# A second feed-forward's input rounding moved into the attention ahead of it, shared among three engines, and a gate folded earlier at the start

## What was changed

1. The rounding of feed-forward 1's input leaves feed-forward 1 and takes place in attention 1, one sequence (128x256 elements) at a time. VectorE takes the block maxima and the exponent step, ScalarE the excess step, GpSimd everything else: the scale, its reciprocal by a power of -1, the product, and four steps that round and scale back. The two last sequences' GpSimd work comes after the loop over sequences, and VectorE's exponent step of the last one stands ahead of the three last norm stages.
2. In feed-forward 1 the first products no longer wait for a rounded input, and its turns hold the hidden values' work alone.
3. In the start phase the loads are counted in three semaphores, so TensorE's first transposes wait for the constants only; group 1 is normalised before the gate is folded; the first queries, keys and values are made before group 1 is turned and before the first gate columns; small tables are made later.

```diff
@@ phase_pre0 @@
             x_v = x.rearrange("(t p) c -> p t c", p=P)
-            sp.dma_start(cst[:], consts.rearrange("p (i n) -> p i n", n=P)).then_inc(S.w_in, 16)
+            sp.dma_start(cst[:], consts.rearrange("p (i n) -> p i n", n=P)).then_inc(S.cst_in, 16)
             for g in range(NG):
                 if g == 2:
-                    sp.wait_ge(S.w_in, 16 * N_LOADS)
+                    sp.wait_ge(S.mat_in, 16 * N_MORE)
                 sp.dma_start(S.x_all[:, now(g), :], x_v[:, now(g), :]).then_inc(S.x_in[g], 16)
...
+            sf = Steps(dve, steps_fold)
+
             def fold_gate():
 
+                dve.wait_ge(gate_done, 1)
+                dve.tensor_copy(S.gcol[:], p_gate[:, 0, :]).then_inc(gcol_ready, 1)
+                dve.wait_ge(S.mat_in, 16 * N_MORE)
+                dve.tensor_tensor(S.gshift[:], p_gate[:, 1, :], S.gb_row[:], ALU.add)
+                dve.tensor_copy(S.wo_g[:, 0:D], S.m("wo")).then_inc(wo_ready, 1)
+                dve.wait_ge(fold_done, 1)
+                dve.tensor_copy(S.wo_g[:, D:ROW], p_wo[:, 0, :]).then_inc(wo_ready, 1)
+                dve.tensor_copy(S.xbias_g[:], p_wo[:, 1, :]).then_inc(bias_ready, 1)
+                dve.wait_ge(v_folded, 1)
+                dve.tensor_tensor(S.row[:, ROWI["b_o"], :], S.row[:, ROWI["b_o"], :], p_fold[:, 0:D], ALU.add
+                                  ).then_inc(row_ready, 1)
+                dve.wait_ge(bias_ready, 1)
+                sf.mark(dve.tensor_tensor(S.xbias_g[:], S.xbias_g[:], p_fold[:, D:ROW], ALU.add))
+
+            def small_tables():
+
+                dve.memset(S.ks[1][:], 1.0).then_inc(ks_set, 1)
                 dve.wait_ge(exp_ready, 1)
-                sf = Steps(dve, steps_fold)
-                dve.tensor_scalar(gw[:], S.gw_sb[:], S.v("ln2_g"), None, ALU.mult).then_inc(gate_scaled, 1)
                 sf.link(dve.tensor_scalar(lna[:, 1:2], lna[:, 0:1], 1.0, None, ALU.add))
                 dve.reciprocal(lna[:, 2:3], lna[:, 1:2]).then_inc(base_ready, 1)
                 dve.tensor_copy(S.before_b[:], S.more[:, MORE["before"]:MORE["before"] + P])
-                dve.tensor_copy(S.wo_g[:, 0:D], S.m("wo")).then_inc(wo_ready, 1)
-                dve.wait_ge(gate_done, 1)
-                dve.tensor_copy(S.gcol[:], p_gate[:, 0, :]).then_inc(gcol_ready, 1)
-                dve.tensor_tensor(S.gshift[:], p_gate[:, 1, :], S.gb_row[:], ALU.add).then_inc(shift_ready, 1)
-                dve.wait_ge(fold_done, 1)
-                dve.tensor_copy(S.wo_g[:, D:ROW], p_gate[:, 2, :]).then_inc(wo_ready, 1)
-                dve.tensor_copy(S.xbias_g[:], p_gate[:, 3, :]).then_inc(bias_ready, 1)
-                dve.wait_ge(v_folded, 1)
-                dve.wait_ge(bias_ready, 1)
-                sf.mark(dve.tensor_tensor(S.xbias_g[:], S.xbias_g[:], p_fold[:, D:ROW], ALU.add))
-                dve.tensor_tensor(S.row[:, ROWI["b_o"], :], S.row[:, ROWI["b_o"], :], p_fold[:, 0:D], ALU.add
-                                  ).then_inc(row_ready, 1)
-                sf.sync()
 
...
-            for u in range(2):
-                dve.memset(S.ks[u][:], 1.0).then_inc(ks_set, 1)
+            dve.memset(S.ks[0][:], 1.0).then_inc(ks_set, 1)
             statistics(0)
             statistics(1)
             normalised(0)
+            dve.wait_ge(S.w_in, 16 * N_FIRST)
+            dve.tensor_scalar(gw[:], S.gw_sb[:], S.v("ln2_g"), None, ALU.mult).then_inc(gate_scaled, 1)
+            normalised(1)
             fold_gate()
-            for t in range(NG + 1):
+            statistics(2)
+            for t in range(1, NG + 1):
                 if t + 1 < NG:
                     normalised(t + 1)
                 if t + 2 < NG:
                     statistics(t + 2)
+                if t == 1:
+                    small_tables()
                 if t >= 1:
                     keep_gates(t - 1)
...
-            act.dma_start(S.mat[:], mats).then_inc(S.w_in, 16)
-            act.dma_start(S.row[:], bcast(rows, len(ROWS_BC) * D)).then_inc(S.w_in, 16)
-            act.dma_start(S.gb_row[:], bcast(gate_b, E)).then_inc(S.w_in, 16)
-            act.dma_start(S.b1_rows[:], b1v).then_inc(S.w_in, 16)
+            act.dma_start(S.mat[:], mats).then_inc(S.mat_in, 16)
+            act.dma_start(S.row[:], bcast(rows, len(ROWS_BC) * D)).then_inc(S.mat_in, 16)
+            act.dma_start(S.gb_row[:], bcast(gate_b, E)).then_inc(S.mat_in, 16)
+            act.dma_start(S.b1_rows[:], b1v).then_inc(S.mat_in, 16)
             for i in range(3):
-                act.dma_start(b2_in[i * E:(i + 1) * E, :], b2).then_inc(S.w_in, 16)
-            act.wait_ge(S.w_in, 16 * N_LOADS)
-            act.activation(lna[:, 0:1], S.v("log_a"), ACT.Exp, scale=-1.0).then_inc(exp_ready, 1)
+                act.dma_start(b2_in[i * E:(i + 1) * E, :], b2).then_inc(S.mat_in, 16)
             sa = Steps(act, steps_act)
             second_norm(0)
+            act.wait_ge(S.w_in, 16 * N_FIRST)
             turned(0)
+            act.activation(lna[:, 0:1], S.v("log_a"), ACT.Exp, scale=-1.0).then_inc(exp_ready, 1)
+            act.wait_ge(S.cst_in, 16)
             sa.mark(act.mul(S.hb_r[:], S.v("b_r"), 0.5))
             sa.mark(act.mul(S.hb_i[:], S.v("b_i"), 0.5))
...
-            pe.wait_ge(S.w_in, 16 * N_LOADS)
+            pe.wait_ge(S.cst_in, 16)
             turn_x(0)
+            pe.wait_ge(S.w_in, 16 * N_FIRST)
             pe.wait_ge(gate_scaled, 1)
             pe.matmul(p_gate[:, 0, :], S.more[:, MORE["centre_d"]:MORE["centre_d"] + P], gw[:], start=True, stop=True)
             pe.matmul(p_gate[:, 1, :], S.v("ln2_b").broadcast_to([P, P]), S.gw_sb[:], start=True, stop=True
                       ).then_inc(gate_done, 1)
             pe.wait_ge(gcol_ready, 1)
-            pe.wait_ge(shift_ready, 1)
-            pe.matmul(p_gate[:, 2, :], S.more[:, MORE["wo_t"]:MORE["wo_t"] + P], S.gcol[:], start=True, stop=True)
-            pe.matmul(p_gate[:, 3, :], S.v("b_o").broadcast_to([P, P]), S.gcol[:], start=True, stop=True
+            pe.matmul(p_wo[:, 0, :], S.more[:, MORE["wo_t"]:MORE["wo_t"] + P], S.gcol[:], start=True, stop=True)
+            pe.matmul(p_wo[:, 1, :], S.v("b_o").broadcast_to([P, P]), S.gcol[:], start=True, stop=True
                       ).then_inc(fold_done, 1)
             turn_h(0)
+            pe.wait_ge(S.mat_in, 16 * N_MORE)
             pe.wait_ge(wo_ready, 2)
-            pe.wait_ge(bias_ready, 1)
             pe.matmul(p_fold, S.v("b_v").broadcast_to([P, P]), S.wo_g[:], start=True, stop=True).then_inc(v_folded, 1)
-            for t in range(NG):
+            qkv(0)
+            turn_x(1)
+            turn_h(1)
+            gate_columns(0)
+            for t in range(1, NG):
                 if t + 1 < NG:
                     turn_x(t + 1)
                     turn_h(t + 1)
                 if t == 1:
-                    pe.wait_ge(row_ready, 1)
+                    pe.wait_ge(steps_fold, 1)
...
@@ phase_attention @@
-            NX = GROUP // BLK
-            xw, xm = sb("xw", [P, GROUP]), sb("xm", [P, GROUP])
-            amax_x, inv_x = sb("amax_x", [P, NX]), sb("inv_x", [P, NX])
-            steps_x = sem("steps_x")
+            NX = 2 * D // BLK
+            xw, xm = sb("xw", [P, 2 * D]), sb("xm", [P, 2 * D])
+            amax_x, inv_x = sb("amax_x", [P, NB, NX]), sb("inv_x", [P, NX])
+            minus_one, rounder = sb("minus_one", [P, NX]), sb("rounder", [P, 1])
+            steps_x, x_largest, x_scaled, x_split, x_cut = (
+                sem(n) for n in ("steps_x", "x_largest", "x_scaled", "x_split", "x_cut"))
         block = ctx.enter_context(nc.Block())
...
+            def source(c):
+
+                return S.y_all[:, 2 * c:2 * c + 2, :].rearrange("p n c -> p (n c)")
+
+            def scaled_input(c):
+
+                amax = amax_x[:, c, :]
+                pool.wait_ge(x_largest, c + 1)
+                sx.link(pool.tensor_scalar(amax, amax, 1.0 / 6.0, 1e-12, ALU.mult, ALU.max))
+                sx.link(pool.tensor_tensor(inv_x[:], amax, minus_one[:], ALU.pow))
+                sx.link(pool.tensor_scalar(inv_x[:], inv_x[:], 1.0 - 2.0 ** -24, None, ALU.mult))
+                pool.tensor_tensor(by_block(xw[:]), by_block(source(c)), bc_last(inv_x, NX, BLK), ALU.mult
+                                   ).then_inc(x_scaled, 1)
+
+            def rounded_input(c):
+
+                pool.wait_ge(x_cut, c + 1)
+                sx.link(pool.tensor_tensor(xm[:], xm[:], rounder[:].broadcast_to([P, 2 * D]), ALU.add))
+                sx.link(pool.tensor_tensor(xw[:], xw[:], xm[:], ALU.add))
+                sx.link(pool.tensor_tensor(xw[:], xw[:], xm[:], ALU.subtract))
+                sx.mark(fp4_value(pool, xw[:], NX, amax_x[:, c, :], source(c)))
+                sx.sync()
+
+            if layer == 1:
+                sx = Steps(pool, steps_x)
+                sx.mark(pool.memset(minus_one[:], -1.0))
+                sx.mark(pool.memset(rounder[:], ROUNDER))
             pool.sem_inc(steps_split, 2)
```

(122 more changed lines are left out.)

## The computation

```python
x = L0_attn_x                                  # (16, 256, 128)
xn = layernorm(x)
s = recurrence(xn)                             # layer 0, sequence part
g = silu(attention_and_experts(xn))            # layer 0: attention, 8 experts, best two by a gate
x = x + s * g
xn = layernorm(x)                              # layer 1
s = L1_attention(xn)                           # 16 heads of 8, k and q normalised
g = silu(L1_ffn(xn))
return x + s * g

def fp4_quant_dequant(x):                      # blocks of 16 along the last dimension
    scale = maximum(max(abs(xb), axis=-1) / 6.0, 1e-12)
    idx = searchsorted(_MID, abs(xb / scale))
    return _GRID[idx] * sign(xb) * scale

def fp4_linear(x, w):
    return fp4_quant_dequant(x) @ fp4_quant_dequant(w).T

def L1_ffn(x, w_gate, w_up, w_down):           # 128 -> 352 -> 128
    h = silu(fp4_linear(x, w_gate)) * fp4_linear(x, w_up)
    return fp4_linear(h, w_down)
```

## Baseline

| What | us |
|---|---|
| median of 3 runs (lowest, highest) | 1034.98 (1031.14, 1039.38) |
| the profiled execution's own time | 1035.91 |
| its span | 1034.1 |
| VectorE busy in the span | 806.5 (78%) |
| TensorE busy in the span | 808.6 (78%) |
| GpSimd busy in the span | 395.1 (38%) |
| last projection of attention 1 read by VectorE (`s_all` from `bank`) | at 886.28 |
| first TensorE work of feed-forward 1 | at 887.67 |
| VectorE exponent step of the input, 128x512, mean of 7 | 0.43 |
| GpSimd two-operand step on 128x512 (`o` from `z` and `s_all`), mean of 7 | 1.36 |

### One profiled run, no edit

How to read it: one execution, slowest core, us unless ns; L and a number is a source line. 1 busy time by engine, 2 the same in 40 slices (tenths; PEclk the granted TensorE clock), 3 DMA queues, 4 the chain that set the end, 5 groups by cost and what they waited for, 6 DMA issues and landing times. The chain is left out here.

```text
span 1034.1 us, 23133 instructions
## 1 busy us (share of the span) xinstructions
PE 808.6 (78%) x6866; PEld 475.2 (46%) x6866; DVE 806.5 (78%) x1749; ACT 611.8 (59%) x1270; POOL 395.1 (38%) x684
## 2 busy tenths in 40 slices
PE   4878899999826788888885555659999999676776
PEld 3633333333315667667774223313333333355555
DVE  6758899999774445455663899879999997799984
ACT  3856677777633455666653488747777777333342
POOL 6852333334414666566662133231112111022331
PEclk9978999999956899999998666659999999888885
DMA  4791422222002433333342145532222220000001
GB/s 138 242 309 49 147 78 75 77 77 82 21 6 80 133 123 122 117 123 109 123 137 86 58 162 168 158 123 77 69 66 76 65 70 26 0 1 21 21 11 30
DMA packets 114716, 94.52 MB, mean 91 GB/s; under 512 B 10783, under 2 KB 102714, under 8 KB 114512
## 3 DMA queue, kind: packets, MB, share of 16 engines
q1 hardware_dynamic: 109104, 83.31, 25.9%
q0 software_dynamic: 4608, 8.93, 2.9%
q10 hardware_dynamic: 928, 1.32, 0.4%
HBM read 59.18 MB, written 34.08 MB: 90 GB/s over the span
## 5 line engine op out<-in xcount | busy, mean ns | idle before, releaser
L1186 ACT ACTIVATE pr<-score 128x512 f32<-128x512 f32 x512 | 279.2, 600 | 110.3 <-PE score L1254 110.0
L390 DVE TENSOR_REDUCE neg_max<-bank 128x2 f32<-128x512 f32 x480 | 303.3, 683 | 7.5 <-PE bank L374 6.2
L1254 PE MATMUL score<-qs,ks 51*128 51x256 bf16 x1024 | 179.0, 277 | 13.8 <-DVEq L1154 5.2
L374 PE MATMUL bank<-ks,qs 48*128 48x256 bf16 x960 | 168.2, 278 | 0.0
L1272 PE MATMUL p_o<-pr,vs 128*18 128x256 f32 x2048 | 163.7, 390 | 0.6 <-ACT pr L1186 0.6
L1254 PEld LDWEIGHTS score<-qs,ks 51*128 51x128 bf16 x1024 | 64.8, 95 | 155.4 <-DVE neg_max L390 48.9
L399 POOL TENSOR_TENSOR max_parts<-neg_max,one 128x16 bf16<-128x16 f32 x64 | 14.2, 221 | 269.3 <-DVE neg_max L390 259.9
L1453 POOL DMA_INDIRECT y_scratch<-y_all,to_i x72 | 80.5, 1119 | 61.9 <-DVE y_all L1539 51.6
L1654 ACT ACTIVATE hid<-p_ha,b_slot 128x128 f32<-128x128 f32 x144 | 44.8, 363 | 95.4 <-PE p_hd L1765 67.0
L1447 POOL DMA_INDIRECT y_all<-hn_scratch,token_i x72 | 74.2, 1031 | 50.8 <-DVEq L1520 29.2
L1539 DVE COPY y_all<-p_y 128x128 f32<-128x128 f32 x72 | 20.8, 289 | 86.5 <-PE p_y L1776 46.4
(11 more groups left out here) (324 smaller groups left out, 1633.6 us busy)
## 6 DMA issues: line engine op xcount, KB each, us to landing
w_now<-w_dram SPq DMA_DIRECT2D x72, 256.0 KB
ks<-k_scratch SPq DMA_DIRECT2D x128, 96.0 KB, 2.2
qs<-q_scratch SPq DMA_DIRECT2D x128, 96.0 KB, 2.3
k_scratch<-parts SPq DMA_DIRECT2D x16, 384.0 KB, 2.8
q_scratch<-parts SPq DMA_DIRECT2D x16, 384.0 KB, 3.0
k_scratch<-parts SPq DMA_DIRECT2D x16, 256.0 KB, 2.3
q_scratch<-parts SPq DMA_DIRECT2D x16, 256.0 KB, 2.8
both<-y_scratch SPq DMA_DIRECT2D x8, 512.0 KB, 3.9
```

Source lines behind the costliest of these rows:

```text
L374: return pe.matmul(bk[:, qt * L:(qt + 1) * L], S.qs[u][rows, place(h), qt * P:(qt + 1) * P], S.ks[u][rows, place(h), :], start=True, stop= ...
L390: return dve.tensor_reduce(S.neg_max[:, h // (H // 2), :, col:col + 1], bk[:].rearrange("p (q t) -> p q t", t=L), AX.X, ALU.max, negate=True)
L1186: act.activation(pr[s % N_PR][:, 2 * k:2 * k + 2, :], score[k][:], ACT.Exp, scale=SCALE).then_inc(exp_done, 1)
L1254: scored = pe.matmul(score[k][:, j, :], ks[u][rows, place(h), kt * P:(kt + 1) * P], qs[u][rows, place(h), :], start=True, stop=True)
```

## Measured

New time over old: 1.013, so slower.

The changed kernel took 1049.11 us (median of 10 runs, 1045.23 to 1053.54) against 1035.02 us (1031.14 to 1039.38) for the kernel before on the same chip: ratio 1.013, 95% interval 1.0105 to 1.0156. The forecast was 1025.5 us, 1015 to 1037. On another chip, later, the same pair measured 1041.43 against 1031.30 us, ratio 1.0095, interval 1.0065 to 1.0125. The change made the kernel slower by about one per cent. The profiled execution took 1040.61 us, its span 1038.8 us.

What follows compares the result with a forecast made beforehand. VectorE and the loop through TensorE were taken to set the pace where the rounding leaves, and a nearly always busy VectorE the second attention's period. 1035 - 21 + 9 + 5 - 2.5 = about 1025.5 us, range 1015 to 1037.

Steps and rivals of the forecast that it cites:

- GpSimd was said to have room: Second attention: GpSimd, busy under 3 of 13 us, has room for its 7 us, but not at the end.
- the strongest way to end slower: Second attention: GpSimd's rounding delays next maxima split 1.5 us a sequence, feed-forward saves only 12; about 1046 us; over 1% slower: 0.09.
- VectorE's new steps: Second attention: half a reduction and half an exponent step lengthen the period some 0.6 us a sequence, +9 us over 14 to 15.
- The end of the attention: Second attention's end: last sequence's scaling starts late and VectorE's last norm stages stand behind it, +5 us before the feed-forward.
- The feed-forward: Feed-forward without input rounding: seven turns of 12.0 to 12.7 us, TensorE keeping full granted clock, about 21 us saved.
- The start: Start phase: the new order brings the second group forward by about 2.5 us, most of which should last.

## Looking back

### Why the prediction was wrong

The main cause of the slower kernel is the place of GpSimd's four rounding steps in its own queue. They are released by ScalarE's step after the seventh of a sequence's eight pairs of exponentials and hold the queue for 3.1 us (from 739.69 to 742.76 in the sequence shown below), and the split of the second half's maxima, which TensorE needs next, stands behind them. With these four steps alone left out, a sequence of the second attention took 11.9 us instead of 13.7 and the kernel 1013.6 us against 1032.0 for the kernel before; with the scaling left out instead, a larger piece of GpSimd's work, it stayed at 13.8 us and the kernel was 0.7% slower than before. With all of the work kept and the order changed (the four steps behind that split, the scaling and VectorE's and ScalarE's steps moved too) it was 12.6 us and the kernel 0.6% faster than before.

**GpSimd was said to have room, being busy under 3 of 13 us, so its work was put at nothing within the loop.** This step failed, and it was the decisive one: fourteen sequences went from 164.9 to 192.4 us, and with the four steps left out they took 166.6, so 25.8 of the 27.5 us lost come from these steps. The busy share says that there is room, not when. The timeline of the kernel before had the numbers. ScalarE's seventh pair of exponentials starts at 737.67, the eighth at 738.97, and GpSimd's split of the second half at 740.54:

```profile
737.67 1.12 ACT L1186 ACTIVATE pr<-score 128x512 f32<-128x512 f32 x2
...
738.97 1.08 ACT L1186 ACTIVATE pr<-score 128x512 f32<-128x512 f32 x2 [0.18 <-PE score L1254]
...
740.54 0.21 POOL L399 TENSOR_TENSOR max_parts<-neg_max,one 128x16 bf16<-128x16 f32 x1 [5.14 <-DVE neg_max L390]
...
741.92 0.28 PE L382 MATMUL bank<-ident_b,max_parts 128*24 128x128 bf16 x2
```

ScalarE's step can start at 738.8 and end at 739.3; 3.1 us of rounding end at 742.4, almost two microseconds after the split was due and 0.5 us after TensorE had already turned its result. The timeline of the changed kernel shows just that:

```profile
739.15 0.54 ACT L257 ACTIVATE xm<-xm,cut 128x256 f32<-128x256 f32 x1
...
739.76 0.61 POOL L1070 TENSOR_TENSOR xm<-xm,rounder 128x256 f32<-128x256 f32 x1 [3.83 <-ACT xm L257]
...
742.06 0.62 POOL L289 TENSOR_TENSOR y_all<-xw,amax_x 128x256 f32<-128x256 f32 x1
...
742.76 0.21 POOL L400 TENSOR_TENSOR max_parts<-neg_max,one 128x16 bf16<-128x16 f32 x1
...
743.80 0.28 PE L383 MATMUL bank<-ident_b,max_parts 128*24 128x128 bf16 x2 [1.37 <-POOL max_parts L403]
```

GpSimd waits 3.83 us for ScalarE, then rounds while the maxima of the split lie ready, and TensorE stands still for 1.37 us at L383, with the scores of its next step behind it in its queue. The changed kernel's waits between 720 and 850 us (engine, tile, line, waited for; total us, times, longest):

```profile
ACT pr L1245 <- PE score L1322: 41.3, 48, 2.4
POOL xm L1070 <- ACT xm L257: 36.5, 10, 4.0
...
PEld bank L383 <- POOL max_parts L403: 16.9, 15, 1.7
PE bank L383 <- POOL max_parts L403: 12.3, 9, 1.4
```

In the kernel before neither of the last two lines is there. The prediction did name this as the strongest way to end slower, with 1.5 us a sequence, but gave a kernel slower by over 1% a chance of only 0.09; it measured 1.8 us. It tied it to a feed-forward that keeps its low clock and saves only 12 us, which did not happen. Its about 1046 us for the two together is also a wrong sum: 1.5 us in each of 14 sequences is 21 us, which alone leads from 1025.5 to 1046.5, and with 9 us less saved in the feed-forward it would be about 1055 us.

**VectorE's new steps were put at +9 us, 0.6 us a sequence, since it was busy 12.92 of 13 us.** The term was mis-sized: with all of GpSimd's rounding work out and these steps kept, fourteen sequences took 166.6 us against 164.9, which is 1.7 us in all. Ten maxima in a row had started 0.60 to 0.72 us apart, 0.626 on average, and started 0.60 us apart when there was more to do.

**The end of the attention was put at +5 us.** It measured +4.9: the interval from the fifteenth to the sixteenth and last of VectorE's reciprocals, of which there is one a sequence, went from 9.60 to 14.47 us. The power took 2.93 us on 16 elements, where 2.9 had been worked out from its times on 2 and 4, and the last divide stands behind the last exponent step, which waits for it:

```profile
906.08 2.93 POOL L1062 TENSOR_TENSOR inv_x<-amax_x,minus_one 128x16 f32<-128x16 f32 x1
...
909.43 0.62 POOL L1064 TENSOR_TENSOR xw<-y_all,inv_x 128x256 f32<-128x256 f32 x1
910.09 0.29 DVE L252 TENSOR_SCALAR xm<-xw 128x256 int32<-128x256 int32 x1 [10.49 <-POOL xw L1064]
910.30 0.35 DVE L1134 RECIPROCAL o_rec<-bank 128x32 f32<-128x32 f32 x1
```

**The feed-forward was to save 21 us, at 12.0 to 12.7 us a turn and a full clock.** It saved 22.5 us, at 12.1 us a turn on average. The granted clock, the third number from the end in these rows, was 0.83 in the middle of the feed-forward before,

```profile
914.00:990.00 76.00, 54.67 (x266) 44.82 (x265) 72.14 (x93) 29.69 (x43) 20.50 (x13) 0.83 0.05 14
```

and 0.98 with the change:

```profile
930.00:1010.00 80.00, 62.00 (x340) 45.70 (x340) 73.11 (x66) 36.01 (x50) 29.25 (x17) 0.98 0.06 17
```

Over the whole feed-forward, its start and end included, it went from 0.78 (887 to 1034 us) to 0.89 (915 to 1038 us), so full clock was right for the middle alone.

**The start was to give 2.5 us, most of it lasting.** The first reciprocal of attention 0 came at 95.56 instead of 96.61 us, 1.05 us earlier, and the last at 282.32 instead of 282.41, so nothing lasted. The second group itself did come forward, its queries by 3.1 us (24.03 instead of 27.10), but of that 1.25 us was left when TensorE turned the last group (51.45 instead of 52.70), and 0.14 us at the fourth sequence's reciprocal (137.94 instead of 138.08). Both traces show TensorE waiting about 4 us for the loads of queries between 108 and 140 us, but which wait took the gain was not tried.

Against the forecast of 9.5 us saved, the phases that changed lost 9.9 us. The four steps that were put at nothing are 25.8 us of that distance, and the VectorE term that was put 7 us too high hid part of them.

### What to carry to other kernels

Work moved to an engine with idle time goes into its queue at a place, and what stands behind it waits. Before it is put there, write down from the timeline when its last input arrives, add its own length, and compare that with the time at which the next thing in the same queue is needed; here 739.3 + 3.1 against 740.5 gave the answer. If it does not fit, look for a gap that does: with the same steps behind the split instead of ahead of it, and the steps that feed them moved to suit, a sequence took 1.1 us less.

### What was not expected of the hardware

VectorE's instructions in a row overlap in the records, and with 12.92 of 13 us busy there was still about 0.4 us of slack in a period of 11.8 us: new steps of 0.40 and 0.28 us, which took 0.33 and 0.20 us from their start to the next start, lengthened it by 0.12.

GpSimd's added work did not make VectorE's maxima longer: they took 683 ns on average before and 681 ns after, in the stretch from 705 to 833 us. In the feed-forward it is otherwise, in both kernels. With the change, VectorE's product of two tensors in SBUF takes 2.72 us where GpSimd's addition is under way at its start:

```profile
962.77 1.26 POOL L2297 TENSOR_TENSOR o<-o,x_all 128x512 f32<-128x512 f32 x1
962.79 2.72 DVE L2334 TENSOR_TENSOR hn<-hv,inv_h 128x1408 f32<-128x1408 f32 x1
```

In the kernel before, the same product with GpSimd idle took 1.62 us:

```profile
997.58 1.62 DVE L2304 TENSOR_TENSOR hn<-hv,inv_h 128x1408 f32<-128x1408 f32 x1
```

The addition ends at 964.03, and 1.62 us later is 965.65, near the product's end at 965.51. The Trainium skill, "SBUF — State Buffer", section "Who interferes with whom", says that a VectorE instruction with two inputs in SBUF contends with a GpSimd instruction that reads SBUF, that the one that comes second waits for the whole instruction, and that a reduction does not contend. This trace agrees on all three, by the 2.72 us, by the end that follows the addition's, and by VectorE's reduction of the same tile `hv`, which took 1.62 us in each of the eight turns although GpSimd was at work during seven of them.

One of the eight products met the addition in the kernel before and five of eight with the change, and their mean went from 1764 to 2314 ns, 4.4 us in all. The products are not the whole of it. In the turn at 946.28 the product took 1.62 us, but a short step of VectorE's ahead of it took 1.19 us beside GpSimd's other addition,

```profile
948.71 1.27 POOL L2295 TENSOR_TENSOR o<-z,s_all 128x512 f32<-128x512 f32 x1
948.86 1.19 DVE L294 TENSOR_SCALAR amax_h<-amax_h 128x88 f32<-128x88 f32 x1
```

where it had taken 0.21 us in the turn at 923.79, with GpSimd idle:

```profile
926.37 0.21 DVE L294 TENSOR_SCALAR amax_h<-amax_h 128x88 f32<-128x88 f32 x1
```

The next short step of VectorE at L2331 took 0.57 us in the turn at 946.28 and 0.46 in the one at 958.71, and 0.21 at 923.79. In each of the two later turns the added time comes to about 1.35 us. The turn from 923.79 took 11.1 us, those from 946.28 and 958.71 took 12.4 and 12.5, so the meetings are about as long as the difference. This is read from the trace and was not tried by a run.
